# A decoder layer on eight cores: new lists of operations for every engine, and the cos and sin products in one instruction

**Trace summary.** One profiled execution on the slowest core, in us unless ns is written; L12 is line 12 of the kernel. 1 busy time (PEld: TensorE's weight loads), 2 busy tenths in 40 slices (PEclk: granted clock), 3 DMA queues, 4 the chain that ended last, 5 costly groups with the idle time before them and its releaser, 6 DMA issues.

```text
span 231.6 us, 4787 instructions; the slowest of 8 cores (228.8 to 231.6 us)
## 1 busy us (share of the span) xinstructions
PE 180.0 (78%) x1734; PEld 154.6 (67%) x1734; DVE 189.1 (82%) x410; ACT 99.5 (43%) x194; POOL 108.7 (47%) x124
## 2 busy tenths in 40 slices
PE   0287475776799798998998999999999897642642
...
DVE  4899999999899978999987867555598788777591
ACT  2242532465645575727814445245322444522121
POOL 3106668759878799989342070420022223333000
PEclk9999887999999999999999999999999999995555
...
GB/s 145 238 235 163 116 188 131 180 209 170 236 89 102 28 183 181 93 107 198 94 103 65 4 2 4 1 3 6 34 0 4 0 4 1 1 21 18 0 0 35
...
## 3 DMA queue, kind: packets, MB, share of 16 engines
...
...
## 4 chain that ended last, share of the span: by engine, by line
PE 38%; DVE 21%; POOL 20%; issue 12%; DMA 4%; ACT 2%; SPq 1%; POOLq 0%; DVEq 0%; ACTq 0%
PE slot L632 10%; PE slot L555 8%; POOL ffn_rows L989 4%; POOL split L391 4%; POOL ffn_rows L1023 3%; PE slot L613 3%; POOL ffn_rows L1036 3%; POOL rope_sums L1067 3%; PE slot L801 3%; DVE wqk_lo L1202 2%; POOL rope_sums L1068 2%; PE slot L603 2%; PE slot L579 2%; PE slot L817 2%; DVE rope L1318 2%
## 5 line engine op out<-in xcount | busy, mean ns | idle before, releaser
L632 PE MATMUL slot<-V,probs 101*100 101x68 f32 x256 | 25.1, 251 | 0.0
L632 PEld LDWEIGHTS slot<-V,probs 101*100 101x100 f32 x256 | 24.2, 168 | 0.4 <-issue 0.2
L1036 POOL TENSOR_TENSOR ffn_rows<-ffn_rows 128x512 f32<-128x512 f32 (+2 forms) x8 | 11.3, 1417 | 24.3 <-DVE ffn_rows L1161 24.3
L555 PE MATMUL slot<-xT_hi,wqk_hi 128*128 128x200 f16 x80 | 21.6, 270 | 0.0
L555 PE MATMUL slot<-xT_lo,wqk_hi 128*128 128x200 f16 x80 | 21.5, 269 | 0.0
L555 PE MATMUL slot<-xT_hi,wqk_lo 128*128 128x200 f16 x80 | 21.4, 268 | 0.0
L925 ACT ACTIVATE split<-rope_sums 128x400 f16<-128x400 f32 x20 | 10.7, 535 | 21.3 <-POOL rope_sums L1068 14.4
L726 PE MATMUL slot<-pick,bqk_rows 84*128 84x200 bf16 x40 | 10.8, 271 | 9.7 <-DVE wqk_lo L1202 4.3
L579 PE MATMUL slot<-maskM,idb 100*100 100x400 bf16 x48 | 16.1, 335 | 2.2 <-issue 1.2
L555 PE MATMUL slot<-wo_hi,attn_outT_hi 128*100 128x256 f16 x64 | 17.4, 273 | 0.0
L555 PE MATMUL slot<-wo_hi,attn_outT_lo 128*100 128x256 f16 x64 | 17.4, 272 | 0.0
...
## 6 DMA issues: line engine op xcount, KB each, us to landing
...
```

The costliest lines, as they stand in the source:

```text
L555: ins = pe.matmul(out, a(x), b(y), start=(first and i == 0), stop=(last and i == len(pairs) - 1))
L632: ins = pe.matmul(tile(at, *t)[0:T, n // 4, (n % 4) * W:(n % 4) * W + W], PR[kind][0:keys, p, n * T:(n + 1) * T], v, start=True, stop=True)
L1036: pool.tensor_tensor(w, w, wf[2][0:rows, 0:m * cols], ALU.subtract).then_inc(row_sub, 1)
```

**Timings so far.**

- time, median of 3 runs: 233.04 us (233.0 to 233.13)
- span of the profiled execution, slowest core: 231.6 us
- spans of the eight cores: 228.8 to 231.6 us
- TensorE busy: 180.0 us (78%)
- VectorE busy: 189.1 us (82%)
- GpSimd busy: 108.7 us (47%)
- ScalarE busy: 99.5 us (43%)

**Task.**

```python
x = x + attn(layernorm(x))          # 32 query heads, 8 key heads of 64, rope, causal, sinks
x = x + xattn(layernorm(x), ctx)    # 16 heads of 16, keys and values from a latent of 64
x = x + ffn(layernorm(x))           # 256 -> 704 -> 256, reordered and quantized to fp8

def _apply_rope(x, cos, sin):
    x1, x2 = jnp.split(x, 2, axis=-1)
    return jnp.concatenate([x1 * cos - x2 * sin, x2 * cos + x1 * sin], axis=-1)

def ffn(x):
    qx, sx, sc = _reorder_quantize_x(xf, up_reorder_index)
    g = _qlinear(qx, sx, sc, w_gate, ...);  u = _qlinear(qx, sx, sc, w_up, ...)
    t = silu(g) * u
    qt, st, sct = _reorder_quantize_x(t, down_reorder_index)
    return _qlinear(qt, st, sct, w_down, down_reorder_index)
```

**Patch.** The five lists in `ORDERS` are laid anew; they have the same units. The semaphore values that go by a position in a list are now taken from the list of the engine that signals: `abs_rdy` and the high halves of the weights from ScalarE's list, the count of quantized rows from the list of the engine that makes them. The tables of cos and sin lie in one tensor, and the two products of a `qk` are one VectorE instruction that reads each number of PSUM twice; GpSimd no longer waits for the first product by itself, and the semaphore `rope_rot` is gone.

```diff
-        cosT = sb("cosT", [P, N], F32)
-        sinT = sb("sinT", [P, N], F32)
+        sincos = sb("sincosT", [P, 2, N], F32)
+        cosT = sincos[:, 1, :]
...
-        ab = ROT[:, 0:4 * N].rearrange("p (i k n) -> p i k n", i=2, k=2)
-        abcos = ROT[:, 4 * N:8 * N].rearrange("p (i k n) -> p i k n", i=2, k=2)
+        rot = ROT[:].rearrange("p (i s k n) -> p i s k n", i=2, s=2, k=2)
...
                     wait(pool, drained(at, *unit))
-                    wait_at(pool, rope_rot, g, QUADS, n + 1)
                     wait_at(pool, rope_lo[n % 2], g, QUADS // 2, n // 2)
-                    pool.tensor_tensor(rsum[:, k, 0, :], abcos[:, k, 0, :], ab[:, k, 1, :], ALU.subtract)
-                    pool.tensor_tensor(rsum[:, k, 1, :], abcos[:, k, 1, :], ab[:, k, 0, :], ALU.add).then_inc(rope_sum, 1)
+                    pool.tensor_tensor(rsum[:, k, 0, :], rot[:, k, 1, 0, :], rot[:, k, 0, 1, :], ALU.subtract)
+                    pool.tensor_tensor(rsum[:, k, 1, :], rot[:, k, 1, 1, :], rot[:, k, 0, 0, :], ALU.add).then_inc(rope_sum, 1)
...
-                    dve.tensor_tensor(abcos[:, k], x, cosT[:].unsqueeze(1).broadcast_to([P, 2, N]), ALU.mult).then_inc(rope_rot, 1)
-                    dve.tensor_tensor(ab[:, k], x, sinT[:].unsqueeze(1).broadcast_to([P, 2, N]),
-                                      ALU.mult).then_inc(free_sem(at, *unit), 1)
+                    dve.tensor_tensor(rot[:, k], x.unsqueeze(1).broadcast_to([P, 2, 2, N]),
+                                      sincos[:].unsqueeze(2).broadcast_to([P, 2, 2, N]), ALU.mult).then_inc(free_sem(at, *unit), 1)
...
-            def round_rows(g, job, x, k, m, s):
+            def round_rows(g, at, x, k, m, s):
...
-                dve.wait_ge(abs_rdy, job)
+                dve.wait_ge(abs_rdy, abs_at[at])
...
-                    dve.wait_ge(hi_done, split_at[n] + 1)
+                    dve.wait_ge(hi_done, split_hi_at[n] + 1)
```

Of the lists, the heads of the DMA queue's and of VectorE's, and the ends of TensorE's and VectorE's:

```diff
 sp
-        0.wload.0 0.load 0.consts.0 0.wload.1 0.wload.11 0.indices 0.wload.5 0.wload.2 0.wload.3 0.wload.10 0.consts.1
+        0.load 0.consts.0 0.wload.0 0.wload.1 0.indices 0.consts.1 0.wload.2 0.wload.6 0.wload.3 0.wload.11
 dve
-        0.ln.1 0.bias 0.nrm.1 0.wsplit.1 0.wsplit.0 0.xT.1 0.onehot 0.wsplit.3 0.wsplit.10 0.qk.0 0.wsplit.2 0.qk.1
-        0.count.d 0.count.u 0.wsplit.11 0.qk.2 0.wsplit.4 0.qk.3 0.split.1 0.wsplit.5 0.wsplit.6 0.split.2 0.qk.4
+        0.ln.1 0.bias 0.nrm.1 0.wsplit.1 0.wsplit.0 0.xT.1 0.onehot 0.qk.0 0.wsplit.2 0.qk.1 0.qk.2 0.split.1
+        0.wsplit.3 0.wsplit.11 0.wsplit.6 0.wsplit.4 0.wsplit.5 0.qk.3 0.count.d 0.qk.4 0.split.2 0.split.3
...
 pe
-        1.S.c.1.1 1.V.c.1.1 0.D.0 1.OT.c.1.0 1.qT.0 1.Y.c.1.0 0.tT.1 1.U.0 1.G.0 0.D.1 1.tT.0 1.qT.1 1.G.1 1.U.1 1.D.0
-        1.tT.1 1.D.1
+        1.mT.c.1.0 1.OT.c.0.0 0.tT.0 0.G.1 1.Y.c.0.0 0.U.1 1.S.c.1.0 1.V.c.1.0 1.S.c.1.1 1.V.c.1.1 1.OT.c.1.0
+        0.D.0 1.Y.c.1.0 1.qT.0 0.tT.1 1.G.0 1.U.0 0.D.1 1.tT.0 1.qT.1 1.G.1 1.U.1 1.D.0 1.tT.1 1.D.1
...
 dve
-        1.V.c.1.1 1.y.0 1.OT.c.1.0 1.Y.c.1.0 1.ln.3.1 1.U.0 1.G.0 1.nrm.3.1 1.h.0 1.hk.0 1.tq.0 1.y.1 1.G.1 1.U.1 1.h.1
-        1.hk.1 1.tq.1 1.D.0 1.D.1
+        1.y.0 1.Y.c.1.0 1.ln.3.1 1.G.0 1.U.0 1.h.0 1.nrm.3.1 1.hk.0 1.tq.0 1.y.1 1.G.1 1.U.1 1.h.1 1.hk.1 1.tq.1
+        1.D.0 1.D.1
```

More of the change, by code:

```diff
@@ L70 @@
-        1.split.5 0.wload.20 1.split.6 1.kload 1.split.7 1.qload.1 1.qload.2 1.split.8 1.split.9 1.cload 1.qload.3
-        0.mask_rows.6 0.xkload 1.mT.a.0.0 0.mask_rows.7 0.mT.c.0.0 1.mT.a.1.0 0.mT.c.1.0 1.xkload 1.mT.c.0.0 1.mT.c.1.0
-        0.D.0 0.D.1 1.D.0 1.D.1
+        0.load 0.consts.0 0.wload.0 0.wload.1 0.indices 0.consts.1 0.wload.2 0.wload.6 0.wload.3 0.wload.11
+        0.wload.5 0.wload.10 0.wload.4 0.wload.7 0.split.0 0.split.1 0.wload.8 1.load 0.wload.9 0.split.2
+        0.split.3 0.kload 0.consts.2 0.split.4 0.split.5 0.wload.13 0.cload 0.split.6 0.qload.1 0.split.7
@@ new lines @@
+        0.later.0 0.qload.0 0.split.8 0.qload.2 0.split.9 0.wload.16 0.qload.3 0.later.1 1.split.0 0.wload.17
+        0.sink 1.split.1 0.mT.a.0.0 1.cload 0.wload.12 1.split.2 0.wload.22 0.wload.19 0.wload.14 0.wload.15
+        1.split.3 0.mT.a.1.0 1.qload.0 0.wload.21 1.split.4 0.wload.18 0.wload.20 1.split.5 1.kload 1.split.6
+        1.split.7 1.qload.1 1.qload.2 1.split.8 1.split.9 1.qload.3 0.xkload 1.mT.a.0.0 0.mT.c.0.0 0.mask_rows.6
+        0.mask_rows.7 1.mT.a.1.0 0.mT.c.1.0 1.xkload 1.mT.c.0.0 1.mT.c.1.0 0.D.0 0.D.1 1.D.0 1.D.1
@@ L73 @@
     """),
     "pe": units("""
[L75 to L88, removed]
@@ L89 @@
-        1.M.c.1.0 1.xv.1 1.M.c.1.1 1.V.c.0.1 1.mT.c.1.0 0.tT.0 0.G.1 1.OT.c.0.0 0.U.1 1.Y.c.0.0 1.S.c.1.0 1.V.c.1.0
-        1.S.c.1.1 1.V.c.1.1 0.D.0 1.OT.c.1.0 1.qT.0 1.Y.c.1.0 0.tT.1 1.U.0 1.G.0 0.D.1 1.tT.0 1.qT.1 1.G.1 1.U.1 1.D.0
-        1.tT.1 1.D.1
+        0.bias 0.xT.1 0.qk.0 0.qk.1 0.count.u 0.qk.2 0.count.d 0.qk.3 0.qk.4 0.qk.5 0.qk.6 0.v.0 0.qk.7 0.qk.8
+        0.qk.9 0.v.1 1.xT.1 1.v.1 1.qk.0 1.qk.1 0.sink 0.M.a.0.1 1.qk.2 0.M.a.1.0 0.ctxT 0.M.a.0.0 1.qk.4
+        0.M.a.0.2 0.turn_rows.0 1.v.0 0.M.a.0.3 0.M.a.1.1 0.M.a.1.2 0.mT.a.0.0 0.M.a.1.3 1.qk.3 1.qk.5 1.qk.6
@@ new lines @@
+        0.S.a.0.0 0.S.a.0.1 0.turn_rows.1 0.V.a.0.0 0.mT.a.1.0 0.S.a.0.2 1.qk.7 0.V.a.0.1 0.OT.a.0.0 0.S.a.0.3
+        0.V.a.0.2 0.turn_rows.2 0.S.a.1.0 0.OT.a.0.2 0.OT.a.0.1 0.V.a.0.3 0.S.a.1.1 0.V.a.1.0 1.qk.9 0.S.a.1.2
+        0.OT.a.0.3 0.V.a.1.1 1.qk.8 0.S.a.1.3 0.turn_rows.3 0.V.a.1.2 0.Y.a.0.0 0.OT.a.1.0 0.Y.a.0.1 0.Y.a.0.2
+        0.Y.a.0.3 1.M.a.0.0 0.OT.a.1.1 0.V.a.1.3 0.xk 1.M.a.1.0 0.OT.a.1.2 1.M.a.0.1 0.OT.a.1.3 1.M.a.1.1
+        0.Y.a.1.0 0.Y.a.1.1 0.Y.a.1.2 0.Y.a.1.3 0.xT.2.0 1.M.a.0.2 0.turn_rows.4 1.M.a.0.3 0.xq.0 0.xv.1
@@ new lines @@
+        1.M.a.1.2 1.mT.a.0.0 0.xT.2.1 1.M.a.1.3 0.xv.0 1.ctxT 0.M.c.0.1 0.M.c.0.0 0.xq.1 1.mT.a.1.0 1.S.a.0.0
+        1.S.a.0.1 0.M.c.1.1 0.mT.c.0.0 1.V.a.0.0 1.xk 1.V.a.0.1 1.S.a.0.3 0.M.c.1.0 1.OT.a.0.1 0.S.c.0.0
+        1.S.a.0.2 0.turn_rows.5 0.V.c.0.0 1.V.a.0.3 1.OT.a.0.0 0.S.c.0.1 0.mT.c.1.0 1.V.a.0.2 1.S.a.1.0
+        0.V.c.0.1 1.OT.a.0.3 0.S.c.1.0 0.turn_rows.6 1.OT.a.0.2 1.S.a.1.1 0.OT.c.0.0 1.V.a.1.0 1.S.a.1.2
+        1.Y.a.0.0 1.Y.a.0.1 1.Y.a.0.2 1.Y.a.0.3 0.V.c.1.0 0.Y.c.0.0 0.S.c.1.1 1.xT.2.0 1.OT.a.1.0 1.V.a.1.2
@@ new lines @@
+        1.xq.0 0.turn_rows.7 1.V.a.1.1 0.V.c.1.1 1.OT.a.1.2 1.OT.a.1.1 1.S.a.1.3 0.OT.c.1.0 1.M.c.0.0 1.M.c.0.1
+        0.qT.0 1.V.a.1.3 0.Y.c.1.0 0.U.0 0.G.0 1.mT.c.0.0 1.Y.a.1.0 1.OT.a.1.3 1.Y.a.1.1 1.Y.a.1.2 1.Y.a.1.3
+        1.S.c.0.0 1.xv.0 1.xT.2.1 1.V.c.0.0 1.xq.1 1.S.c.0.1 1.xv.1 1.M.c.1.0 1.M.c.1.1 1.V.c.0.1 0.qT.1
+        1.mT.c.1.0 1.OT.c.0.0 0.tT.0 0.G.1 1.Y.c.0.0 0.U.1 1.S.c.1.0 1.V.c.1.0 1.S.c.1.1 1.V.c.1.1 1.OT.c.1.0
+        0.D.0 1.Y.c.1.0 1.qT.0 0.tT.1 1.G.0 1.U.0 0.D.1 1.tT.0 1.qT.1 1.G.1 1.U.1 1.D.0 1.tT.1 1.D.1
@@ L92 @@
     """),
     "act": units("""
[L94 to L107, removed]
+        0.wsplit.1 0.wsplit.0 0.xT.1 0.wsplit.2 0.wsplit.6 0.wsplit.11 0.split.0 0.split.1 0.wsplit.3
@@ new lines @@
+        0.wsplit.10 0.wsplit.4 0.wsplit.5 0.wsplit.7 0.split.2 0.split.3 0.count.d 0.count.u 0.wsplit.9
+        0.wsplit.8 0.split.4 0.split.5 0.split.6 0.scale_rows.0 0.split.7 1.xT.1 0.split.8 0.split.9 0.wsplit.13
+        0.ctxT 1.split.0 0.wsplit.16 0.scale_rows.1 1.split.1 0.turn_rows.0 1.split.2 0.masks.0 0.masks.1
+        1.split.3 0.S.a.0.0 0.S.a.0.1 0.turn_rows.1 0.scale_rows.2 0.wsplit.19 1.split.4 0.S.a.0.2 0.wsplit.15
+        0.wsplit.12 1.split.5 0.OT.a.0.0 0.wsplit.17 0.S.a.0.3 0.turn_rows.2 0.wsplit.14 0.S.a.1.0 0.OT.a.0.1
@@ new lines @@
+        0.OT.a.0.2 0.wsplit.22 0.S.a.1.1 0.scale_rows.3 0.OT.a.0.3 1.split.6 0.S.a.1.2 0.wsplit.18 0.turn_rows.3
+        1.split.7 0.masks.2 0.scale_rows.4 0.OT.a.1.0 0.wsplit.20 0.wsplit.21 0.S.a.1.3 0.OT.a.1.1 1.split.8
+        1.split.9 0.xk 0.OT.a.1.2 0.OT.a.1.3 0.xzero 0.xT.2.0 0.turn_rows.4 0.xq.0 0.xv.1 0.xT.2.1 1.ctxT 0.xv.0
+        0.xq.1 1.S.a.0.0 1.S.a.0.1 0.scale_rows.5 1.xk 1.S.a.0.3 0.S.c.0.0 1.OT.a.0.1 0.turn_rows.5
+        0.scale_rows.6 1.S.a.0.2 1.OT.a.0.0 0.S.c.0.1 1.S.a.1.0 1.OT.a.0.3 0.S.c.1.0 0.turn_rows.6 1.OT.a.0.2
@@ L108 @@
+        0.scale_rows.7 1.S.a.1.2 1.S.a.1.1 0.OT.c.0.0 1.xT.2.0 0.S.c.1.1 1.OT.a.1.0 0.y.0 1.xq.0 0.turn_rows.7
+        1.OT.a.1.2 1.OT.a.1.1 0.OT.c.1.0 1.S.a.1.3 0.qT.0 0.h.0 1.OT.a.1.3 0.y.1 1.S.c.0.0 1.xv.0 1.xT.2.1
+        0.tq.0 1.xq.1 1.S.c.0.1 1.xv.1 0.qT.1 1.OT.c.0.0 0.h.1 0.tT.0 1.S.c.1.0 0.tq.1 1.y.0 1.S.c.1.1
+        1.OT.c.1.0 0.D.0 1.qT.0 0.tT.1 1.h.0 0.D.1 1.tq.0 1.y.1 1.qT.1 1.h.1 1.tq.1 1.tT.0 1.tT.1
     """),
     "pool": units("""
-        0.zero 0.ln.1 0.nrm.1 0.qk.0 0.qk.1 0.split.0 0.qk.2 0.count.u 0.qk.3 0.qk.4 0.qk.5 1.ln.1 0.mask_rows.0 0.qk.6
@@ L111 @@
[L111 to L115, removed]
+        0.zero 0.ln.1 0.qk.0 0.qk.1 0.split.0 0.count.u 0.qk.2 0.qk.3 0.qk.4 0.qk.5 0.mask_rows.0 1.ln.1 0.qk.6
@@ new lines @@
+        0.nrm.1 0.qk.7 0.qk.8 0.qk.9 0.round_rows.0 1.qk.0 1.qk.1 1.split.0 1.qk.2 1.nrm.1 0.mask_rows.1
```

(25 more changed lines are left out.)

33 lines of the change are left out of this document (25 added, 8 removed).

**After the run.** New time over old: 1.0133, so slower.

| | before | after |
|---|---|---|
| time, median | 233.02 us | 236.07 us (235.21 to 254.67, 4 runs) |
| ratio to before, 95% interval | | 1.0133 (1.0096 to 1.017) |
| span of the profiled execution, slowest core | 231.6 us | 233.4 us (its own time 235.21 us) |
| spans of the eight cores | 228.8 to 231.6 us | 231.0 to 233.4 us |
| VectorE busy, slowest core | 189.1 us | 184.7 us |

The change made the kernel 1.3% slower.

The account below looks back on a forecast made before the run. VectorE was taken to bound the kernel up to about 70 us, TensorE later. Gains of 1.0 (merged product), 0.4 (head) and 0.4 (end) sum to 1.8 us, so 233.0 becomes 231.2 us, range 228.6 to 233.9 us.

Parts of the forecast that it names:

- The size of the merged product: VectorE, projections: one instruction over 800 numbers near 976 ns instead of 1.12 us, saving about 0.15 us each time.
- half of the saving in the full part of VectorE: Roughly 14 of 20 projections where VectorE is full: 2.0 us can count, half taken for GpSimd's chain, 1.0 us.
- the new head of the lists gains 0.4 us through the earlier input: Head of the queue: input rows come first, estimated to gain 0.4 us for the first normalization.
- the new tail gains 0.4 us by taking the cross attention's last output before the down projection: End: last cross attention output transposed and projected before or around the down projection formerly ahead of it, gaining 0.4 us.
- taking the gate ahead of the up product gives nothing: End: ScalarE starts its function earlier, but VectorE runs without a gap from 205.93 to 208.09 with the same units; no gain.
- The strongest way to the other side: TensorE's full stretch: some ten waits of 0.3 us from the new lists, a loss of about 1.2 us, 234.2 us.

**Why the prediction was wrong.**

The prediction was 231.2 us, 1.8 us faster; the kernel took 236.07 us against 233.02, 3.1 us slower, beyond its range of 228.6 to 233.9 us. The main cause is the new order of the lists, which was worth two small gains in the prediction and cost the whole loss: with the new lists and the old two products the ratio to before was 1.0112, with the old lists and the merged product 1.0023 (0.9994 to 1.0051).

- **The size of the merged product** was right: 0.15 us saved for each projection were expected, 985 ns against 563 + 560 ns is 0.14.
- **That half of the saving in the full part of VectorE, 1.0 us, would reach the end** failed. With the merging alone, TensorE's last weighted values started at 197.6 us against 197.8 before and the time did not fall (232.92 and 233.47 us). VectorE was busy for 24.5 of the 25 us from 15 to 40 us before; that says that it is full, not that the chain runs through its products. Which wait takes the saving back was not isolated. Under the new lists the merging gave no gain beyond the intervals either (1.0133 with it, 1.0112 without).
- **That the new head of the lists gains 0.4 us through the earlier input** is the step that failed most. No row stood behind the 0.4, and the rest of the new order in the head was priced at nothing. The input did come first, and the first statistics started 0.25 us earlier (7.21 against 7.46 us in core 5). But further on the new order took back far more. GpSimd's power function for the normalization of group 1 stood behind the weight rows and their gather, so that VectorE waited 2.0 us for it, and then VectorE's own two operations took 2.7 us instead of 0.7 beside three operations of GpSimd; TensorE waited for what came behind them. With that function moved forward, the second half of the value weights split earlier too, and the old tail, the ratio went from 1.01 to 0.9978 (0.9949 to 1.0007). That is 1.2%, about 2.8 us of 233, and all of the head's loss. TensorE waited 4.8 us for the value weights as well, near 30 us, but in the repaired kernel that wait ended 2.7 us earlier and another one took up the gain. The two moves ran together. In the trace of one core 1.9 us of the gain can be followed to 41 us and 1.0 us from 49 us on; the median span of the cores fell by 1.8 us (231.3 to 229.5), and what makes up the rest was not traced.
- **That the new tail gains 0.4 us by taking the cross attention's last output before the down projection** failed in sign, and no row stood behind this 0.4 either. With the new tail the granted clock goes to half in six of eight profiled cores, between 188 and 203 us; with the old tail behind the same new head it did so in none of eight. Where the clock held, the new tail took 27.1 to 27.2 us from the last weighted values to the last down projection, no longer than the old one (27.1 to 27.6); where it fell between 200 and 203 us, 28.3 to 29.4 us. The step considered the order of the work and left out TensorE's clock. Why this order lets it fall is open. The exchange opens a wait of 0.7 us on TensorE near 200 us, beside 0.4 and 0.2 near 188, 0.2 to 0.7 near 192, and twice 0.97; but the old tail has 0.3, 0.4, twice 0.97 and 0.85 us, and two cores of the new one with the same waits kept their clock until 209 us.
- **That taking the gate ahead of the up product gives nothing**, as VectorE had the same units between the gate and the product with the function, rests on a misreading. The rest of a normalization stood there before and stands behind that product now, and the stretch is 1.9 instead of 2.2 us. For the end it held as far as it goes: the tail at full clock is no shorter than before by more than 0.5 us.
- **The strongest way to the other side** named waits of TensorE from the new lists, but in the stretch where TensorE is full, ten of 0.3 us. That stretch stayed full (39.7 us busy of 40 from 110 to 150 us, 39.0 before). The losses came in two places instead, in the part where VectorE was the full engine, and at the end. TensorE had slack in the first, and the prediction took slack for safety: it was idle for 8.3 us between 15 and 40 us before, and a single late input still delayed what stood behind it in its list.

The two places don't simply add. Against the kernel with the merged product alone, the median span of the cores rose by 1.0 us from the head (231.3 against 230.3) and by 1.3 us from the tail on top (232.6); in the times of the kernel the tail's part on top is within the noise (1.01 and 1.0133). With the old head the new tail cost 1.7 us of the median span, but the kernel took 239.16 us (1.0224 against 1.0023), since the time is that of the slowest core, and single cores ended up to 7 us behind their neighbours (238.5 against 231.5 us). The Trainium skill, "TensorE: Matmul & The Clock Gate", section "A second HAM failure mode: psum-queue depth-cycling", tells of a kernel whose short but frequent idle times between groups of matmuls made the clock go back and forth between half and full. The traces here agree in that no long gap was needed: in the five cores whose clock fell between 200 and 203 us, no gap of TensorE from 185 us to the fall was longer than 0.97 us. They don't show that the gaps are the cause. With the down projection moved ahead of the transposed output, which fills the gap of 0.7 us, the falls near 200 us came at 203 to 205 us in four cores, and 235.62 us is not told apart from the full change.
